# Losses of eight experts by their quadratic form, chosen in the same group of tokens

### What does this kernel compute?

```python
def _L1_ffn_ref(x, W_base, b_base, Wd1, bd1, Wd2, bd2, Wa_down, ba_down, Wa_up, ba_up):
    E = 8; D = 128; DO = 128; R = 64; H = 32
    base = jnp.einsum('btd,do->bto', x, W_base) + b_base
    h = jax.nn.relu(jnp.einsum('btd,edh->ebth', x, Wd1) + bd1[:, None, None, :])
    recon = jnp.einsum('ebth,ehd->ebtd', h, Wd2) + bd2[:, None, None, :]
    losses = jnp.mean((recon - x[None]) ** 2, axis=(2, 3))
    idx = jnp.argmin(losses, axis=0)
    a = jax.nn.relu(jnp.einsum('btd,bdr->btr', x, Wa_down[idx]) + ba_down[idx][:, None, :])
    adapter_out = jnp.einsum('btr,bro->bto', a, Wa_up[idx]) + ba_up[idx][:, None, :]
    return base + adapter_out
```

### Which lines change?

The squared error is multiplied out: |h W + b - x|^2 = h (W W^T) h + 2 h W b - 2 h W x + |x|^2 - 2 b x + |b|^2. The products of the decoders with themselves are made once, masked to each expert's own 32 rows ("gram"), and "wb" is the same for W b. For each group and each half of the experts (four of them fill the 128 rows) two products go into one bank of PSUM: the decoders by x, and gram by h. VectorE adds wb, multiplies by h and sums by block; "own" (-2 on an expert's own rows) separates the experts before the product with ones. The terms in x alone are summed once a group, by VectorE from x and from ScalarE's x squared, and GpSimd puts the rest together. The choice of group i is made in iteration i, its base product is issued at the end of that iteration, and its adapters are masked by GpSimd in the same iteration; adapter-up and what follows stay one iteration later. The banks for encodings and adapter-down are three instead of two, and the order of these products is changed. The tables of inputs hold the decoders transposed.

```diff
-        for kind, u, c in (("a", g, 0), ("a", g, 1), ("h1", g + 1, 0), ("a", g, 2), ("a", g, 3), ("h1", g + 1, 1)):
+        for kind, u, c in (("a", g, 0), ("a", g, 1), ("a", g, 2), ("a", g, 3), ("h1", g + 1, 0), ("h1", g + 1, 1)):
...
-        d2 = sb("d2", [P, E, D])
+        gram = sb("gram", [P, 2, P])
+        wb_parts, wb = sb("wb_parts", [P, 2, 4]), sb("wb", [P, 2])
...
         h1 = sb("h1", [P, 2, GT])
-        diff = sb("diff", [P, 3, GT])
-        sq = sb("sq", [P, 3, GT])
-        sums = sb("sums", [P, 2, E, B])
+        x_sq = sb("x_sq", [P, GT])
+        cross = sb("cross", [P, 2, GT])
+        sums = sb("sums", [P, 2, B])
+        x_sums = sb("x_sums", [P, 2, 2, B])
+        by_expert, rest = sb("by_expert", [P, 2, E, B]), sb("rest", [P, 2, E, B])
...
             def _(pool):
                 nc.gpsimd.memset(ones[:, :], 1.0).then_inc(ones_ready, 1)
-                nc.gpsimd.memset(d2[:, :, :], 0.0).then_inc(d2_zero, 1)
-                pool.wait_ge(core.w_loaded[3], 16)
-                pool.wait_ge(d2_zero, count(1))
-                for e in range(E):
-                    r, c = slice(H * (e % 4), H * (e % 4 + 1)), e // 4
-                    nc.gpsimd.tensor_copy(d2[r, e, :], w_d2[r, c, :]).then_inc(d2_ready, 1)
-                pool.wait_ge(d2_ready, count(E))
-                nc.gpsimd.memset(km[:, :, :, :, :, :], 0.0).then_inc(km_zero, 1)
-                pool.wait_ge(km_zero, count(1))
+                nc.gpsimd.tensor_scalar(bd2_x[:, :], bd2, -2.0, None, ALU.mult).then_inc(bd2_ready, 1)
+                nc.gpsimd.tensor_tensor(bd2_sq[:, 0, :], bd2, bd2, ALU.mult).then_inc(bd2_ready, 1)
+                pool.wait_ge(bd2_ready, count(2))
+                nc.gpsimd.tensor_scalar(bd2_sq[:, 1, :], bd2_sq[:, 0, :], float(SEQ), None, ALU.mult).then_inc(bd2_ready, 1)
+                pool.wait_ge(bd2_ready, count(3))
...
+
+                def remaining_terms(g):
+                    pool.wait_ge(x_summed, count(2 * g + 2))
+                    after(pool, loss_done, g - 1)
+                    r = rest[:, g % 2, :, :]
+                    nc.gpsimd.tensor_tensor(r, bcast(bd2_x[:, :], 2, B), bcast(x_sums[:, g % 2, 0, :], 1, E), ALU.mult)\
+                        .then_inc(rest_ready, 1)
+                    pool.wait_ge(rest_ready, count(3 * g + 1))
+                    nc.gpsimd.tensor_tensor(r, r, bcast(bd2_sq[:, 1, :], 2, B), ALU.add).then_inc(rest_ready, 1)
+                    pool.wait_ge(rest_ready, count(3 * g + 2))
+                    nc.gpsimd.tensor_tensor(r, r, bcast(x_sums[:, g % 2, 1, :], 1, E), ALU.add).then_inc(rest_ready, 1)
...
@@ -1847,44 +1865,52 @@
                         nc.gpsimd.tensor_tensor(t, t, bcast(mask[:, c, :], 2, SEQ), ALU.mult).then_inc(am_ready, 1)
 
                 for i in range(GROUPS + 2):
+                    if live(i):
+                        remaining_terms(i)
+                    if i == 0:
+                        nc.gpsimd.memset(km[:, :, :, :, :, :], 0.0).then_inc(km_zero, 1)
+                        pool.wait_ge(km_zero, count(1))
                     if live(i - 2):
                         norm_gpsimd(core, nc, pool, ns, i - 2)
-                    if live(i - 1):
-                        mask_down(i - 1)
+                    if live(i):
+                        mask_down(i)
...
+                def weight_products():
+                    for c in range(2):
+                        chunk = w_d2T[:, c * P:(c + 1) * P]
+                        nc.tensor.matmul(quad[c][:, 0:P], chunk, chunk, start=True, stop=True)
+                        nc.tensor.matmul(quad[c][:, P:P + E], chunk, bd2, start=True, stop=True).then_inc(gram_done, 1)
...
-                def reconstruct(g, e):
-                    n = g * E + e
-                    if e % 4 == 0:
-                        pe.wait_ge(down_copied, count(place["h1", g, e // 4] + 1))
-                    after(pe, diff_done, n - 2)
-                    nc.tensor.matmul(recon[n % 3][:, :], d2[:, e, :], h1[:, e // 4, :], start=True, stop=True)\
-                        .then_inc(recon_done, 1)
+                def quadratic(g, c):
+                    after(pe, cross_done, 2 * (g - 1) + c + 1)
+                    nc.tensor.matmul(quad[c][:, :], w_d2T[:, c * P:(c + 1) * P], x_of(g), start=True, stop=False)
+                    pe.wait_ge(down_copied, count(place["h1", g, c] + 1))
+                    nc.tensor.matmul(quad[c][:, :], gram[:, c, :], h1[:, c, :], start=False, stop=True).then_inc(quad_done, 1)
 
                 def losses(g):
-                    pe.wait_ge(red_done, count((g + 1) * E))
-                    after(pe, ns.ready, g - 1)
-                    nc.tensor.matmul(misc[:, 0:E * B], ones[:, :], sums[:, g % 2, :, :].rearrange("p e b -> p (e b)"),
-                                     start=True, stop=True).then_inc(loss_done, 1)
+                    pe.wait_ge(by_expert_ready, count(g + 1))
+                    pe.wait_ge(rest_ready, count(3 * g + 3))
+                    after(pe, ns.ready, g - 2)
+                    for i, t in enumerate((rest, by_expert)):
+                        ins = nc.tensor.matmul(misc[:, 0:E * B], ones[:, :], t[:, g % 2, :, :].rearrange("p e b -> p (e b)"),
+                                               start=(i == 0), stop=(i == 1))
...
                 def turn_norm(g):
-                    if live(g + 1):
-                        pe.wait_ge(chain, count((g + 1) * 8 + 1))
+                    if live(g + 2):
+                        pe.wait_ge(chain, count((g + 2) * 8 + 1))
                     after(pe, ns.ready, g)
...
@@ -1910,108 +1936,106 @@
 
                 encode(0, 0)
                 encode(0, 1)
-                pe.wait_ge(d2_ready, count(E))
+                weight_products()
+                pe.wait_ge(ones_ready, count(1))
+                pe.wait_ge(gram_ready, count(2))
+                pe.wait_ge(wb_ready, count(1))
                 for i in range(GROUPS + 2):
                     if live(i):
-                        reconstruct(i, 0)
-                        reconstruct(i, 1)
-                    if live(i - 1):
-                        losses(i - 1)
-                    if live(i):
-                        reconstruct(i, 2)
+                        quadratic(i, 0)
+                        quadratic(i, 1)
                         adapt_down(i, 0)
-                        reconstruct(i, 3)
-                    if live(i - 1):
-                        base(i - 1)
-                    if live(i):
                         adapt_down(i, 1)
-                        reconstruct(i, 4)
                     if live(i - 1):
                         adapt_up(i - 1, range(0, 2))
                     if live(i):
-                        reconstruct(i, 5)
+                        losses(i)
+                        adapt_down(i, 2)
+                        adapt_down(i, 3)
                     if live(i - 1):
                         adapt_up(i - 1, range(2, 4))
                     if live(i + 1):
                         encode(i + 1, 0)
-                    if live(i):
-                        reconstruct(i, 6)
-                        adapt_down(i, 2)
                     if live(i - 2):
                         turn_norm(i - 2)
-                    if live(i):
-                        reconstruct(i, 7)
+                    if live(i + 1):
+                        encode(i + 1, 1)
                     if live(i - 1):
                         turn_y(i - 1)
                     if live(i):
-                        adapt_down(i, 3)
-                    if live(i + 1):
-                        encode(i + 1, 1)
+                        base(i)
 
...
                 def copy_encoded(g, c):
                     n = place["h1", g, c]
                     act.wait_ge(down_done, count(n + 1))
-                    if g > 0:
-                        act.wait_ge(recon_done, count((g - 1) * E + 4 * (c + 1)))
-                    nc.scalar.activation(h1[:, c, :], down[n % 2][:, :], ACT.Relu, bias=bd1[:, c:c + 1])\
+                    after(act, cross_done, 2 * (g - 1) + c + 1)
+                    nc.scalar.activation(h1[:, c, :], down[n % 3][:, :], ACT.Relu, bias=bd1[:, c:c + 1])\
...
-                def square(g, e):
-                    n = g * E + e
-                    act.wait_ge(diff_done, count(n + 1))
-                    after(act, red_done, n - 2)
-                    nc.scalar.activation(sq[:, n % 3, :], diff[:, n % 3, :], ACT.Square).then_inc(sq_done, 1)
-
+                def square_x(g):
+                    after(act, x_summed, 2 * g)
+                    nc.scalar.activation(x_sq[:, :], x_of(g), ACT.Square).then_inc(x_squared, 1)
+
+                square_x(0)
                 copy_encoded(0, 0)
                 copy_encoded(0, 1)
                 for i in range(GROUPS + 2):
                     if live(i):
-                        square(i, 0)
-                        square(i, 1)
-                        square(i, 2)
```

(166 more changed lines are left out.)

1 line of the change is left out of this document (removed), and 2 rows, old and new, of the table _at.

### Where does the old version spend its time?

The page is one execution under the profiler, slowest core; times in us unless marked ns, Lnnn a source line. Parts: engine busy times, 40 slices in busy tenths (PEclk is TensorE's granted clock), DMA queues, the critical chain, the costliest instruction groups (busy, mean ns, idle before and its releaser), DMA issues. The chain is left out here.

```text
span 2299.3 us, 40169 instructions
## 1 busy us (share of the span) xinstructions
PE 2001.6 (87%) x13353; PEld 1125.6 (49%) x13355; DVE 1653.1 (72%) x3378; ACT 860.1 (37%) x1527; POOL 609.1 (26%) x831
## 2 busy tenths in 40 slices
PE   4669999999999879999999989968887999978855
PEld 2634444444444446666666644425553444435531
DVE  4768877777887757777776759957874666657778
ACT  3622111201211136666666644413332222224445
POOL 4541201210211135545455532232210000022201
PEclk8569999999999989999999999979987999999976
DMA  4403203212320331111111100000002533400001
GB/s 107 155 1 75 57 19 74 56 33 60 69 58 21 75 116 36 36 33 32 32 36 32 33 10 1 1 10 11 11 9 58 132 77 100 105 16 16 12 1 37
DMA packets 129712, 106.44 MB, mean 46 GB/s; under 512 B 93352, under 2 KB 111656, under 8 KB 125104
## 3 DMA queue, kind: packets, MB, share of 16 engines
q1 hardware_dynamic: 129584, 104.83, 18.6%
HBM read 80.85 MB, written 2.97 MB: 36 GB/s over the span
## 5 line engine op out<-in xcount | busy, mean ns | idle before, releaser
L1021 PE MATMUL l0f_acc<-l0f_z,w_all 128*128 128x512 f32 x512 | 228.6, 608 | 15.0 <-DVE l0f_z L1229 15.0
L916 POOL TENSOR_TENSOR l0f_v<-l0f_val,l0f_top 64x256 f32<-64x256 f32 x128 | 78.4, 613 | 487.9 <-DVE l0f_val L1191 479.2
L970 PE MATMUL l0f_work<-w_all,l0f_xs 128*128 128x512 f32 x384 | 183.5, 600 | 15.3 <-DVE l0f_val L1186 14.6
L1021 PEld LDWEIGHTS l0f_acc<-l0f_z,w_all 128*128 128x128 f32 x512 | 99.0, 195 | 144.0 <-issue 123.6
L241 POOL TENSOR_SCALAR var_eps<-mean_var 128x4 f32<-128x4 f32 (+1 forms) x64 | 14.7, 229 | 525.8 <-DVE mean_var L225 524.0
L1191 DVE COPY_PREDICATED l0f_val<-l0f_oh,l0f_work 128x512 f32<-128x512 int32 x160 | 116.7, 730 | 23.7 <-PE l0f_work L970 7.5
L2765 DVE TENSOR_TENSOR l2f_hu<-l2f_act_g,l2f_pu 128x512 f32<-128x512 f32 x104 | 71.2, 685 | 67.6 <-ACT l2f_act_g L2691 66.3
L1687 DVE TENSOR_REDUCE l1x_ms_k<-l1x_sq_k 128x8 f32<-128x512 f32 x64 | 43.9, 686 | 103.2 <-ACT l1x_sq_k L1573 103.2
L2691 ACT ACTIVATE l2f_act_g<-l2f_pg 128x512 f32<-128x512 f32 x104 | 61.6, 594 | 149.7 <-PE l2f_pu L2632 141.8
L2640 PE MATMUL l2f_acc<-l2f_hid,w_all 128*128 128x512 f32 x208 | 107.4, 598 | 10.0 <-DVE l2f_hid L2771 10.0
L2631 PE MATMUL l2f_pg<-xnT_all,w_all 128*128 128x512 f32 x208 | 109.3, 607 | 0.0
(11 more groups left out here) (374 smaller groups left out, 4757.9 us busy)
## 6 DMA issues: line engine op xcount, KB each, us to landing
l0f_first_mask<-onehots SPq DMA_DIRECT2D x32, 512.0 KB, 5.8
w_all<-onehots SPq DMA_DIRECT2D x32, 512.0 KB, 11.7
l1x_v<-l1x_vr SPq DMA_DIRECT2D x256, 64.0 KB, 2.1
w_all<-combination SPq DMA_DIRECT2D x40, 256.0 KB, 5.1
w_all<-in_weights SPq DMA_DIRECT2D x1, 4640.0 KB, 17.2
l0x_m_b<-running_max SPq DMA_DIRECT2D x16, 256.0 KB, 4.6
w_all<-combination SPq DMA_DIRECT2D x16, 224.0 KB, 4.4
w_all<-combination SPq DMA_DIRECT2D x16, 192.0 KB, 4.2
```

The lines of the kernel that those rows point to most:

```text
L916: nc.gpsimd.tensor_tensor(v2[a * SEQ:(a + 1) * SEQ, t % 2, b, :, :], val[r, t % 2, :, :].rearrange("p (c a) k -> p c a k", a=2)[:, :, a, : ...
L970: nc.tensor.matmul(value_banks[e % 3][:, :], xs[:, t * P:(t + 1) * P], ve[:, e, :], start=True, stop=True).then_inc(ve_done, 1)
L1021: nc.tensor.matmul(acc[:, :], oe[:, n % E, n // E, :], z[:, n % Z, :], start=(n == 0), stop=(n == C * E - 1)).then_inc(acc_done, 1)
```

### What were the times without the change?

| | |
|---|---|
| time, median of 3 runs | 2296.75 us (2296.55 to 2300.39) |
| span of the profiled execution | 2299.3 us |
| first encoding of the stage | 1354.03 us from the span's start |
| first and last reconstruction | 1357.7 and 1496.3 us |
| last sum of base and adapter (yT) | 1511.4 us |
| busy in the whole kernel: PE / DVE / ACT / POOL | 2001.6 / 1653.1 / 860.1 / 609.1 us |

### Faster or slower?

Faster: a run takes 1.7% less time than it did.

The changed kernel takes 2260.47 us (median of 4 runs, 2259.73 to 2262.91), the kernel before 2296.66 us (median of 4 runs, 2296.55 to 2300.39). The ratio is 0.9828 with a 95% interval of 0.9813 to 0.9843, which is 36 to 43 us less of 2297 us; the medians of these few runs are 36.2 us apart, at the lower end of that. The two profiled executions have spans of 2299.3 and 2258.3 us. The stage of the second feed-forward, from its first encoding to the first GpSimd operation of the next stage, went from 165.9 us (1354.03 to 1519.95) to 127.1 us (1353.53 to 1480.67): 38.8 us less. The other 2.2 us of the 41.0 between the two spans lie outside the stage, where the six traces of this document lie between 2126.2 and 2133.4 us. So all that matters of the gain is in this stage.

The account below looks back on a forecast made before the run. The prediction took TensorE to bound the loop, with VectorE close behind. Savings of 27.8 us in the loop and 4 at the end, less 1 at the start, gave 31, of which 30 were forecast: 2267 us, between 2259 and 2277.

Parts of the forecast that it names:

- TensorE binds the loop: Loop over groups: TensorE is the limit, busy 19.11 of 20 us, with VectorE at 18.44.
- a product costs 0.86 us and four fall away: TensorE, each group: 19 large products of 0.86 us become 15, as eight reconstructions become four products.
- VectorE would stop binding: VectorE, each group: its work falls from about 17.2 to 10.5 us and no longer binds the loop.
- the size of the new loop: One group: 15.2 us instead of 18.67, from about 14.7 us of TensorE work plus 0.5 us of waits.
- small products (losses and turns): TensorE, each group: some 1.5 us of small products beside the 19 large ones in the kernel before.
- the second product of losses: TensorE, each group: an added small product, put at 0.3 us, within the 14.7 us of work.
- an allowance of 0.5 us for waits on VectorE's order: Each group: 0.5 us of waits added to TensorE's 14.7 us because VectorE's order binds nearly as much.
- a loop of waits through both engines: From losses through TensorE and VectorE to the next losses: 6.3 us, then about 7.5 us, put at 14 to 15.
- The 4 us that the choice in the same group saves at the end of the stage: End of the stage: the last group's choice and part of its masking lie beside its own products, 4 us less.
- The 1 us that the decoders' products and masks cost at the start: Before the first group: the decoders' products and their masks add 1 us.
- The rival: Every group: TensorE waits for losses (2.5 us) and GpSimd (4.05 us), 20.7 us a group, 2309 us; chance of slower 0.03.
- 27.8 + 4 - 1: Whole kernel: 27.8 us less from eight groups, 4 less at the end, 1 more at the start; together 31 less.

### Why was the forecast 6.5 us too slow?

The main cause of the gain is that TensorE does four large products less in each of eight groups, while VectorE's work fell far enough not to stop it. With these products alone put back into the changed kernel, the stage became 27.5 us longer (154.7 against 127.1 us) and the kernel took 2288.5 us: that is 71% of the stage's 38.8 us. VectorE's part is a condition, argued from busy times: it had 17.10 us of work in a group of 18.66 us before and has 11.29 now, so without that cut no group could have become shorter than 17.1 us. No run took products away and left VectorE its work.

With the choice alone put back by one group, the stage became 5.3 us longer (132.4 us) and the kernel took 2266.6 us. The 6.0 us that are left are argued and not shown one by one. TensorE's waits for VectorE's sums are gone, 8.4 us over the eight groups (0.58 us twice, 0.89 five times, 2.76 in the last), and the start of the stage is 1.5 us longer; the 2.76 us lie at the end of the stage, where the choice acts too, so the shares of the two are not parted there. In the kernel before, VectorE's sums cut to 2 of 64 tokens took out all of these waits but 1.9 us in the last group, and brought the stage from 165.9 to 157.4 us.

Point by point:

- That TensorE binds the loop, and that a product costs 0.86 us and four fall away: right. With the four products put back into the changed kernel a group took 17.63 us instead of 14.20, 3.43 more.
- That VectorE would stop binding: right. It fell from 17.10 to 11.29 us a group (forecast: from 17.2 to 10.5), and TensorE is busy in all of a group's 14.20 us.
- The step that failed is the size of the new loop, forecast as 15.2 us a group: it is 14.20 us, and over eight groups that is 8 us. Half of the 1.0 us was TensorE's own work, forecast as 14.7 us: its small products (losses and turns) take 14.20 - 15 x 0.857 = 1.3 us a group, not 1.8. For the kernel before they had been put at 1.5 us, TensorE's busy time less its 19 large products, but that figure holds the tail of the last pass before the wait (a pass lasts 0.59 us, and its successor starts 0.43 us after it); and the second product of losses, put at 0.3 us, adds about 0.12 (both together take 0.39 us to the next start, 1432.22 to 1432.61, the single one before took 0.27).
- The other half was an allowance of 0.5 us for waits on VectorE's order, a loop of waits through both engines put at 14 to 15 us (6.3 us from the losses to the residual, then 7.5). In the trace it is 6.67 us (1418.02 to 1424.69) and then 6.48 us to the next separated sums (1424.69 to 1431.17), together 13.15 us; TensorE arrives 1.05 us later. The sum of the two estimates stood close to TensorE's 14.7 us, so a wait seemed likely, and there is none.
- The 4 us that the choice in the same group saves at the end of the stage: the mechanism held, the size was 5.3 us, by the run with the choice put back (6.5 us behind the first product of the last group, less 1.2 ahead of it). The choice of the last group was forecast to hide behind its own products, and it does. What was not in the sum is that a wait costs more than its length: TensorE's eight passes behind it took 6.56 us with the choice put back and 3.60 without.
- The 1 us that the decoders' products and masks cost at the start: 1.5 us by the traces.
- The rival, in which TensorE waits for losses and for masks in every group: it did not happen. The sums for the product of losses were ready 1.05 us early, and masking (4.05 us) ended at 1438.88 us, more than 5 us before the adapter-up products that read it (1444.70). Its sum started from 14.2 us of TensorE's work a group where the forecast itself had 14.7; from 14.7 it would have come to 21.2 us a group and some 2313 us, not 2309.
- Together: 27.8 + 4 - 1, some 31 us, was the sum, of which 30 were forecast, with no reason for the one held back. The stage gave 8 us more than the sum, the medians of the whole kernel 6.5 us more than the forecast: 2260.5 us against 2267. That is near the lower end of the stated 2259 to 2277 us; by the ratio of 0.9828 the kernel of 2296.7 us comes to 2257, just below it.

### What carries over to other kernels?

Where one engine is the limit of a loop and the next one stands just behind it, work out both after the change. Then take the loop of waits between them from the starts in a trace and not from rounded sums: here half a microsecond a group of caution was counted eight times.

Rewriting a formula so that both engines get less work (a quadratic form for a squared error, four narrow decoders in one 128-row product) pays by what the binding engine is spared, as long as the other stays below it. Here VectorE lost 5.8 us a group and TensorE four products, 3.4 us, and the products alone, put back, took 3.4 us a group back.

The end of a stage deserves a look of its own. Work on the last group that nothing runs beside costs its full length there, though it costs nothing in the loop, and a wait there can leave TensorE with a slower clock for the products behind it.

### What did the runs show of the hardware?

The granted clock after a wait. The same eight passes at the end of the stage, in the changed kernel (first fence), with the choice put back (second) and in the kernel before (third). A row gives the stretch, its length, the busy us of TensorE, its weight loads, VectorE, ScalarE and GpSimd (with their instructions in brackets), and then PEclk, the granted clock as a share of full speed.

```profile
1466.90:1470.60 3.70, 3.55 (x9) 1.29 (x7) 2.31 (x10) 0.00 (x0) 1.20 (x3) 1.00 0.00 0
```

```profile
1463.10:1468.60 5.50, 1.46 (x8) 0.64 (x6) 4.67 (x20) 0.00 (x0) 1.12 (x2) 0.91 0.01 3
1468.60:1475.20 6.60, 6.58 (x10) 2.86 (x11) 1.11 (x4) 0.00 (x0) 4.19 (x5) 0.56 0.00 0
```

```profile
1501.10:1504.70 3.60, 1.35 (x4) 0.52 (x4) 2.79 (x12) 0.00 (x0) 2.01 (x3) 0.86 0.00 0
1504.70:1511.40 6.70, 6.67 (x11) 2.94 (x12) 3.34 (x6) 0.00 (x0) 2.98 (x3) 0.57 0.00 0
```

Two shorter stretches of the kernel before, within the eight passes:

```profile
1506.00:1508.00 2.00, 2.00 (x3) 0.76 (x3) 2.00 (x3) 0.00 (x0) 1.68 (x2) 0.50 0.00 0
1508.00:1510.00 2.00, 2.00 (x3) 0.67 (x2) 0.02 (x1) 0.00 (x0) 0.00 (x0) 0.50 0.00 0
```

Where TensorE went on without a long wait the clock stayed at 1.00, its level of 2.4 GHz. Where it had been busy for only 1.46 of 5.5 us, or 1.35 of 3.6 us behind a wait of 2.76 us, the clock of the passes that followed was 0.56 and 0.57, though TensorE was then busy all the time, and they took 3 us more. These are means of two levels: in the shorter stretches it is 0.50, the level of 1.2 GHz. Masking accounts for little of the 3 us: with the choice put back, the last masked adapters were ready at 1471.56 us (1467.48 + 4.08), so one product of 1.02 us behind them would have ended near 1472.6, and the passes ended at 1475.18 (1468.62 + 6.56). By this estimate about 2.6 us are the clock's. The Trainium skill, "TensorE: Matmul & The Clock Gate", Part 1 (The HAM clock gate), says that TensorE is throttled by default and that activity releases it, with half of the pulses passed when it has been idle; the 0.50 behind the waits and the 1.00 without them agree.

A small VectorE operation beside GpSimd. The product of the one-hot choice with the biases, 64 numbers a partition from two SBUF tensors, in the changed kernel, where it starts inside GpSimd's masking in seven groups of eight, and with the choice put back, where it starts after or just before the masking (x8 is how many there were, then the shortest, the median and the longest in ns):

```profile
L2052 DVE TENSOR_TENSOR l1f_eq<-l1f_oh,cols x8: 224/998/999, 1368.2 to 1465.4; 128x64 f32<-128x64 f32 x8
```

```profile
L2052 DVE TENSOR_TENSOR l1f_eq<-l1f_oh,cols x8: 211/212/315, 1372.0 to 1467.4; 128x64 f32<-128x64 f32 x8
```

It takes 1.00 us beside the masking, about as long as one masking operation (1.05 us), and 0.21 us without it. The Trainium skill, "GPSIMD Engine Reference", section 1 (Specifications), says that GpSimd shares its SBUF interfaces with VectorE, with contention for VectorE instructions that have two SBUF inputs; the 1.00 against 0.21 us agree. By the trace it cost nothing here, since VectorE's sums were ready 1.05 us before TensorE came to them.
